# Patch embedding: high and low parts stacked on 98 rows, two rounded-fp32 products in place of one fp32 product over 49 rows

### What is the reference?

```python
patches = x.reshape(B, n, p, n, p).transpose(0, 1, 3, 2, 4).reshape(B, n * n, p * p)
h = jnp.einsum('bnd,ed->bne', patches, W) + b + pos
h = jnp.concatenate([h, txt], axis=1)
# attention, on layernorm(h)
q, k, v = src @ Wq.T + bq, src @ Wk.T + bk, src @ Wv.T + bv
row_mask = (q[:, :, 0] != 0) & (k[:, :, 0] != 0)
scores = jnp.einsum('bid,bjd->bij', q, k) * scale     # masked rows: -1e9
prob = jax.nn.softmax(scores, axis=-1)                # masked rows: 0
h = h + jnp.einsum('bij,bjd->bid', prob, v) @ Wo.T + bo
# experts: routing from the mean over tokens, top 2 of 8, gelu, weighted sum, then layernorm
h = h + ffn(layernorm(h))
```

### What does the change do?

The image is split into a rounded high part and the remainder; both stand side by side, so that one transpose turns 98 columns (high 49, low 49) instead of 49. The weight `Wt` is loaded twice, side by side, so that its transpose has the same 49 rows twice; it is split into `wt_hi` and `wt_lo` of 98 rows. The embedding is then two fp32r matmuls over 98 rows, patches times `wt_hi` plus patches times `wt_lo`, in place of one fp32 matmul over 49 rows. To make room, `c_row` and `mask` keep two batches in place of eight, and `ones` and `wtT` move to buffers that live only at the start; two small buffers of ones take their place later.

```diff
+KD = 2 * PD
...
-        imp = sb("imp", [P, 2, SIDE, PD], F32, wl)
...
-        wt_sb = sb("wt_sb", [P, DH, PD], F32, wl)
+        wt_sb = sb("wt_sb", [P, DH, 2, PD], F32, wl)
...
+        imp = sb("imp", [P, 2, SIDE, 2, PD], F32R, wl)
...
-        wtT = sb("wtT", [PD, D], F32, ph)
-        pst = sb("pst", [PD, CW], F32, ph)
+        wt_hi = sb("wt_hi", [KD, D], F32R, ph)
+        wt_lo = sb("wt_lo", [KD, D], F32R, ph)
+        pst = sb("pst", [KD, CW], F32R, ph)
...
         def image_views(g):
 
-            return (imp[:, g].rearrange("p j (r k) -> p j r k", r=PATCH),
+            return (imp[:, g, :, 0, :].rearrange("p j (r k) -> p j r k", r=PATCH),
+                    imp[:, g, :, 1, :].rearrange("p j (r k) -> p j r k", r=PATCH),
                     img[:, g, :].rearrange("p (r j k) -> p j r k", r=PATCH, j=SIDE))
...
-            sp.dma_start(wt_sb[:], Wt.rearrange("(h p) k -> p h k", p=P)).then_inc(ld_w, 16)
+            for twice in range(2):
+                sp.dma_start(wt_sb[:, :, twice, :], Wt.rearrange("(h p) k -> p h k", p=P)).then_inc(ld_w, 16)
...
+            pool.wait_ge(im_hi[1], 1)
+            hi, lo, raw_img = image_views(1)
+            pool.tensor_tensor(lo, raw_img, hi.bitcast(F32), ALU.subtract).then_inc(im_act, 1)
...
             act.wait_ge(ld_img[1], 16)
-            act.activation(*image_views(1), ACT.Copy).then_inc(im_act, 1)
+            hi, lo, raw_img = image_views(1)
+            act.activation(hi, raw_img, ACT.Copy).then_inc(im_hi[1], 1)
...
             dve.wait_ge(ld_img[0], 16)
-            dve.tensor_copy(*image_views(0)).then_inc(im_dve, 1)
+            hi, lo, raw_img = image_views(0)
+            dve.tensor_copy(hi, raw_img).then_inc(im_hi[0], 1)
+            dve.wait_ge(im_hi[0], 1)
+            dve.tensor_tensor(lo, raw_img, hi.bitcast(F32), ALU.subtract).then_inc(im_dve, 1)
...
-            dve.tensor_copy(wtT[:], ps[0:PD, 5, 0:D]).then_inc(su_wtt, 1)
+            dve.tensor_copy(wtT[:], ps[0:KD, 5, 0:D])
+            link(dve.tensor_copy(wt_hi[:], ps[0:KD, 5, 0:D]))
+            dve.tensor_tensor(wt_lo[:], ps[0:KD, 5, 0:D], wt_hi[:].bitcast(F32), ALU.subtract).then_inc(su_wtt, 1)
...
-                dve.tensor_copy(c_row[0:r, bass.ds(t, 1)], vf[0:r, j % 2, D + 2:D + 3]).then_inc(v_info, 1)
+                dve.tensor_copy(row_at(c_row, b, c, j, r), vf[0:r, j % 2, D + 2:D + 3]).then_inc(v_info, 1)
...
-                    m = turn(ps[0:PD, g % 4, k * P:(k + 1) * P], imp[:, g // GPI, j, :], P)
+                    m = turn(ps[0:KD, g % 4, k * P:(k + 1) * P],
+                             imp[:, g // GPI, j].rearrange("p a k -> p (a k)").bitcast(F32), P)
...
             def embed(c, j, bank):
-                m = pe.matmul(ps[:, bank, 0:D], pst[:, j * P:(j + 1) * P], wtT[:], start=True, stop=True)
-                m.then_inc(h_ready, 1)
+                pe.matmul(ps[:, bank, 0:D], pst[:, j * P:(j + 1) * P], wt_hi[:], start=True, stop=False)
+                pe.matmul(ps[:, bank, 0:D], pst[:, j * P:(j + 1) * P], wt_lo[:], start=False, stop=True
+                          ).then_inc(h_ready, 1)
```

More of the change, by code:

```diff
@@ L70, in build @@
         ident = sb("ident", [P, P])
-        ones = sb("ones", [P, P])
+        one_col = sb("one_col", [P, 1])
         half_neg = sb("half_neg", [P, TC])
@@ L89, in build @@
         wl = ExitStack()
-        img = sb("img", [P, 2, PATCH * IMG], F32, wl)
-        imp = sb("imp", [P, 2, SIDE, PD], F32, wl)
         wq_sb = sb("wq_sb", [P, DH, D], F32, wl)
@@ L99, in build @@
         bbc = sb("bbc", [P, 2, DH, P], F32, wl)
-        wt_sb = sb("wt_sb", [P, DH, PD], F32, wl)
+        wt_sb = sb("wt_sb", [P, DH, 2, PD], F32, wl)
         bt_row = sb("bt_row", [P, D], F32, wl)
+        wtT = sb("wtT", [KD, D], F32, wl)
+        ones = sb("ones", [P, P], F32, wl)
+        imp = sb("imp", [P, 2, SIDE, 2, PD], F32R, wl)
+        img = sb("img", [P, 2, PATCH * IMG], F32, wl)
         wl.close()
@@ L132, in build @@
         smax = sb("smax", [P, TC, 6], F32, ph)
-        mask = sb("mask", [P, NB * NT], F32, ph)
+        mask = sb("mask", [P, 2 * NT], F32, ph)
         q_zero = sb("q_zero", [P, 2], F32, ph)
-        c_row = sb("c_row", [P, NB * NT], F32, ph)
+        c_row = sb("c_row", [P, 2 * NT], F32, ph)
         ph.close()
@@ L148, in build @@
         small = sb("small", [NB, 16, NE], F32, ff)
+        ones_r = sb("ones_r", [NB, P], F32, ff)
         top_i = sb("top_i", [NB, NE], U32, ff)
@@ L198, in build @@
         im_act = sem("im_act")
+        im_hi = [sem(f"im_hi{g}") for g in range(2)]
         pt_ready = sem("pt_ready")
@@ L241, in build @@
         acc_done = sem("acc_done")
+        r_ones = sem("r_ones")
         r_pe = sem("r_pe")
@@ L325, in patches, with row_at @@
             first = b * NT + NIT // 2
-            return Z[0:PD, bass.ds(first, NIT // 2), :].rearrange("p t d -> p (t d)")[:, lo:lo + n]
+            return Z[0:KD, bass.ds(first, NIT // 2), :].rearrange("p t d -> p (t d)")[:, lo:lo + n]
         def w2_at(W, b, k):
             return W[:, bass.ds((b % 2) * TOPK + k, 1), :, :].rearrange("p o q d -> p (o q d)")
+        def row_at(X, b, c, j, r):
+            return X[0:r, bass.ds((b % 2) * NT + c * TC + j, 1)]
         def xT_at(X, b, h, lo, n):
@@ L339, in image_views @@
         def image_views(g):
-            return (imp[:, g].rearrange("p j (r k) -> p j r k", r=PATCH),
+            return (imp[:, g, :, 0, :].rearrange("p j (r k) -> p j r k", r=PATCH),
+                    imp[:, g, :, 1, :].rearrange("p j (r k) -> p j r k", r=PATCH),
                     img[:, g, :].rearrange("p (r j k) -> p j r k", r=PATCH, j=SIDE))
         def patch_views(g):
-            src = ps[0:PD, g % 4, :].rearrange("p (j b i) -> p b i j", j=4, b=NB // 2)
+            src = ps[0:KD, g % 4, :].rearrange("p (j b i) -> p b i j", j=4, b=NB // 2)
             b0 = (g // GPI) * 4
@@ L437, in _ @@
             pool.memset(ones[:], 1.0).then_inc(c_zero, 1)
+            pool.memset(one_col[:], 1.0)
             pool.memset(half_neg[:], -0.5).then_inc(c_zero, 1)
@@ L448, in _ @@
                                pattern=[[-1, P]], channel_multiplier=1).then_inc(c_ident, 1)
-            pool.wait_ge(ld_w, 16 * 12)
+            pool.wait_ge(im_hi[1], 1)
+            hi, lo, raw_img = image_views(1)
+            pool.tensor_tensor(lo, raw_img, hi.bitcast(F32), ALU.subtract).then_inc(im_act, 1)
+            pool.wait_ge(ld_w, 16 * 13)
             for n, which in enumerate((0, 2)):
@@ L522, in make_x2b @@
                                        ).then_inc(x2b_ready, 1)
+            pool.memset(ones_r[:], 1.0).then_inc(r_ones, 1)
             pool.wait_ge(ld_ffn, 32)
@@ L744, in link @@
                 dve.wait_ge(su_v, step[0])
-            dve.wait_ge(ld_w, 16 * 12)
+            dve.wait_ge(ld_w, 16 * 13)
             dve.wait_ge(c_zero, 9)
@@ L837, in low_v @@
                 dve.wait_ge(v_info, 3 * t + 2)
-                dve.tensor_scalar(mask[0:r, bass.ds(t, 1)], vf[0:r, j % 2, D + 1:D + 2], 0.0, qz, ALU.not_equal, ALU.mult
+                dve.tensor_scalar(row_at(mask, b, c, j, r), vf[0:r, j % 2, D + 1:D + 2], 0.0, qz, ALU.not_equal, ALU.mult
                                   ).then_inc(v_info, 1)
@@ L852, in shift @@
                 r = nrows(c, j)
-                cr = c_row[0:r, bass.ds(t, 1)]
+                cr = row_at(c_row, b, c, j, r)
                 dve.wait_ge(v_info, 3 * (t + 1))
@@ L872, in mask_sum @@
                 dve.wait_ge(rinv_done, t + 1)
-                dve.tensor_tensor(smax[0:r, j, 5:6], mask[0:r, bass.ds(t, 1)], smax[0:r, j, 4:5], ALU.mult
+                dve.tensor_tensor(smax[0:r, j, 5:6], row_at(mask, b, c, j, r), smax[0:r, j, 4:5], ALU.mult
                                   ).then_inc(rs_done, 1)
@@ L1141, in _ @@
                     j = (g % GPI) * 4 + k
-                    m = turn(ps[0:PD, g % 4, k * P:(k + 1) * P], imp[:, g // GPI, j, :], P)
+                    m = turn(ps[0:KD, g % 4, k * P:(k + 1) * P],
+                             imp[:, g // GPI, j].rearrange("p a k -> p (a k)").bitcast(F32), P)
                 m.then_inc(pt_ready, 1)
-            pe.wait_ge(ld_w, 16 * 12)
+            pe.wait_ge(ld_w, 16 * 13)
             for ho in range(DH):
@@ L1152, in _ @@
             for h in range(DH):
-                m = pe.transpose(ps[0:PD, 5, h * P:(h + 1) * P], wt_sb[:, h, :], ident[:])
+                m = pe.transpose(ps[0:KD, 5, h * P:(h + 1) * P], wt_sb[:, h].rearrange("p a k -> p (a k)"), ident[:])
             m.then_inc(su_pe, 1)
@@ L1280, in sum_tokens @@
                 for h in range(DH):
-                    m = pe.matmul(ps[:, 0, h * NB + b:h * NB + b + 1], acc[:, b, h * P:(h + 1) * P], ones[:, 0:1],
+                    m = pe.matmul(ps[:, 0, h * NB + b:h * NB + b + 1], acc[:, b, h * P:(h + 1) * P], one_col[:],
                                   start=True, stop=True)
@@ L1368, in _ @@
             pe.wait_ge(r_v, 6)
```

(5 more changed lines are left out.)

### Where does the old version spend its time?

How to read it: one execution, slowest core, us unless ns; L and a number is a source line. 1 busy time by engine, 2 the same in 40 slices (tenths; PEclk the granted TensorE clock), 3 DMA queues, 4 the chain that set the end, 5 groups by cost and what they waited for, 6 DMA issues and landing times.

```text
span 1222.0 us, 27760 instructions
## 1 busy us (share of the span) xinstructions
PE 1152.4 (94%) x8062; PEld 1113.5 (91%) x8062; DVE 931.6 (76%) x2390; ACT 567.7 (46%) x1174; POOL 460.5 (38%) x937
## 2 busy tenths in 40 slices
PE   7789999999999999999999998499999999999998
PEld 6679989999989999899899998499999999999998
DVE  4758878878778787788788754568788888878885
ACT  2333434433434333334343432476666656667652
POOL 3313434433333434333344333334344344424432
PEclk9689989999999999999999999699999999999999
DMA  5000000000000000000000000412130303113000
GB/s 153 1 1 1 2 1 0 0 1 0 0 1 0 1 1 1 1 1 0 1 0 0 1 1 1 151 27 85 35 97 26 93 21 101 56 59 101 26 21 29
DMA packets 38843, 33.59 MB, mean 27 GB/s; under 512 B 12195, under 2 KB 34419, under 8 KB 38771
## 3 DMA queue, kind: packets, MB, share of 16 engines
q1 hardware_dynamic: 38771, 32.86, 8.7%
HBM read 23.83 MB, written 9.02 MB: 27 GB/s over the span
## 4 chain that ended last, share of the span: by engine, by line
PE 59%; DVE 20%; issue 10%; ACT 5%; DVEq 2%; POOL 1%; DMA 1%; SPq 1%; ACTq 0%; POOLq 0%
PE ps L1192 22%; PE ps L1263 18%; PE ps L1406 11%; PE ps L1132 5%; DVE xn L800 3%; DVE yb L1030 2%; PE ps L1197 2%; ACT gel L693 2%; ACT PT_hi L618 1%; DVE h_lo L1006 1%; DVE PT_lo L926 1%; DVE zs L885 1%; DVE st L888 1%; POOL x2s L521 1%; DVE yb L1025 1%
## 5 line engine op out<-in xcount | busy, mean ns | idle before, releaser
L1263 PE MATMUL ps<-V_hi,PT_hi 128*128 (+5 forms) x648 | 189.1, 292 | 0.0
L1263 PE MATMUL ps<-V_lo,PT_hi 128*128 (+5 forms) x648 | 186.8, 288 | 0.0
L1263 PE MATMUL ps<-V_hi,PT_lo 128*128 (+5 forms) x648 | 186.6, 288 | 0.0
L591 ACT ACTIVATE probs<-ps,smax 128x1101 f32<-128x1101 f32 (+1 forms) x72 | 85.0, 1181 | 212.9 <-DVE smax L860 212.9
L1406 PE MATMUL ps<-w_hi,h_hi 128*128 (+3 forms) x576 | 169.1, 294 | 8.3 <-DVE h_lo L1006 8.3
L693 ACT ACTIVATE gel<-ps,b_cur 128x384 f32<-128x384 f32 (+1 forms) x192 | 106.5, 555 | 124.4 <-PE ps L1192 76.3
L1406 PE MATMUL ps<-w_lo,h_hi 128*128 (+3 forms) x576 | 162.0, 281 | 0.0
L1406 PE MATMUL ps<-w_hi,h_lo 128*128 (+3 forms) x576 | 161.9, 281 | 0.0
L1192 PE MATMUL ps<-xT_hi,G_hi 128*128 (+3 forms) x432 | 149.8, 347 | 1.3 <-DVE G_lo L845 1.3
L1192 PE MATMUL ps<-xT_lo,G_hi 128*128 (+3 forms) x432 | 143.5, 332 | 0.0
L1192 PE MATMUL ps<-xT_hi,G_lo 128*128 (+3 forms) x432 | 143.4, 332 | 0.0
(11 more groups left out here) (179 smaller groups left out, 2876.8 us busy)
## 6 DMA issues: line engine op xcount, KB each, us to landing
w_raw<-in_L_ffn_W SPq DMA_DIRECT2D x32, 512.0 KB, 5.7
out<-yb SPq DMA_DIRECT2D x64, 128.0 KB, 1.7
b_raw<-in_L_ffn_b SPq DMA_DIRECT2D x16, 128.0 KB, 5.9
img<-in_x SPq DMA_DIRECT2D x2, 784.0 KB, 5.4
posb<-in_L_tok_pos SPq DMA_DIRECT2D x1, 1024.0 KB, 8.8
Z<-in_txt SPq DMA_DIRECT2D x1, 616.0 KB
out<-yb SPq DMA_DIRECT2D x8, 77.0 KB
wq_sb<-in_L_attn_Wq SPq DMA_DIRECT2D x1, 256.0 KB, 6.2
```

What stands on the lines that cost most here:

```text
L591: act.activation(probs[0:r, 0:S].rearrange("p (a b) -> p a b", b=SW), scores[0:r], ACT.Exp, bias=smax[0:r, j, 2:3], scale=SCALE, accum_out ...
L1263: m = pe.matmul(ps[0:r, OB, 0:D], PT[0:kr, kt, 0:r], v_at(V, b, kt, kr), start=(n == 0), stop=(n == 3 * NT - 1))
```

### What were the times without the change?

| what | value |
|---|---|
| median of three runs (lowest to highest) | 1221.49 us (1220.01 to 1224.14) |
| profiled execution: own time, span | 1223.77 us, 1222.0 us |
| granted TensorE clock, mean of the span | 0.965 |
| TensorE busy | 1152.4 us, 94% |
| DVE busy | 931.6 us, 76% |
| ScalarE busy, GpSimd busy | 567.7 us (46%), 460.5 us (38%) |
| chain that ended last, by engine | PE 59%, DVE 20%, issue 10%, ACT 5% |
| chain, by line | L1192 22%, L1263 18%, L1406 11%, L1132 5%, L1197 2% |

### What happened to the run time?

The kernel now needs 1.6% less time.

The changed kernel takes 1202.45 us (median of four runs, 1199.34 to 1204.66) against 1222.45 us (four runs, 1220.01 to 1224.14; the first three are those of the table ahead of the prediction): a ratio of 0.9836, 95% interval 0.9806 to 0.9866.

The account below looks back on a forecast made before the run. TensorE was taken to set the pace in the attention loop. A loop saving of 10.5 us less 1.5 us lost at the start made 9 us faster, 1212.5 us, 8 in 10 between 1206 and 1219.

Parts of the forecast that it names:

- the rows were put at nothing: Loop embedding: matmuls over 98 rows in place of 49 were expected to cost nothing.
- the clock was put on the wrong side: Wait for PT_lo: stretched, it brings a slow attention product after all seven waits, 1.7 us each; about 1230 us; slower 0.07.
- The price of the product: Loop embedding: fp32 tile 0.52 us, rounded pair 0.24; 0.28 us saved a tile, 15.7 us over 56 tiles.
- 5 us for what does not count: Loop: 3 us off for the first third of seven passes, 2 more for places where DVE takes over.
- the prediction's 10.5: Attention loop: the saving left of 15.7 us after the 3 us and 2 us taken off.
- the prediction charged 1.5 us: Start: loss from the subtraction (perhaps 1.7 us), one more load and two DVE weight steps, much hidden behind the load.

### Why was the prediction wrong: the direction was right, the rows were put at nothing, and the clock was put on the wrong side?

The main cause of the 20 us is the embedding inside the attention loop, in two parts that were told apart by undoing each alone. The changed kernel took 1202.45 us. With the embedding in plain fp32 over the 98 stacked rows it took 1211.16 us: the rounded product is worth 8.7 us. With the rounded products kept, but only 49 of the 98 rows used, it took 1213.98 us: the height of the operands is worth some 11.5 us. Both are rough, as the kernels were timed at different times: by their shares of the kernel before, timed beside each, they are 9 and 16 us. The prediction (1212.5 us, range 1206 to 1219) had only the first.

**That 98 rows in place of 49 cost nothing, and so do nothing for the time, was the step that failed.** They gain. Between matmuls of 128 rows a group of 49-row embeddings is entered and left with a break: from the last score to the second attention matmul, 1.39 us with 49 rows and 1.00 us with 98, the same two rounded products. In plain fp32 it was 1.98 and 1.59 us. That is 0.39 us in each of 21 groups (three in each of seven passes of the loop), 8 us of TensorE time that the prediction did not name. In passes in which the granted clock stays at 1.00 the rows take 0.6 to 0.7 us off a pass (87.0 to 86.4 in plain fp32, 86.2 to 85.55 rounded), 4 to 5 us in seven passes; the rest of the 11.5 us came with more passes at a lower clock and a later start of the loop's first softmax (67.31 us against 65.13), for which no mechanism is shown. A hint stood in the kernel before: the last score started at 459.14 us and the embedding at 459.41, a step of 0.27 us where the scores before it followed at 0.16 to 0.17. That the rows and not the data type make this step was seen only when each was changed alone (0.27 us with rounded products on 49 rows, 0.17 with plain fp32 on 98). The Trainium skill, TensorEngine Tiling (Array Packing), Key Properties, says that a change of the tiling mode drains TensorE; the trace agrees with such a drain (0.27 us in place of 0.17 on the way in), but shows no mode by name.

**The price of the product was too high, and that the loop's plain gain fits is luck.** The prediction took 0.28 us a tile (0.52 less 0.24). The runs show 0.20 (0.59 us for three tiles, on either height). On the other side it took off 5 us for what does not count (15.7 less 5 is 10.7, where it wrote 10.5), and about twice as much did not: in the first third of each pass nothing was gained. There TensorE waits in passes 2 to 7 for `PT_lo`, the low part of the transposed probabilities, and this wait grew from 1.27 to 1.76 us; a new wait for the exponential, 0.8 us at most, followed. Put together, an estimate from these figures: 0.20 us x 56 tiles + 0.39 us x 21 groups = 19.4 us less work for TensorE, of which 1.45 us x 7 passes = 10.2 us are seen in shorter passes where the clock stays up. That meets the prediction's 10.5, but 4 to 5 us of it are the rows that it had at nothing; the product alone shortens a pass by 0.8 to 0.9 us, 5.5 to 6 us in seven.

**The clock was put on the wrong side.** The prediction saw that the attention product took 4.92 us in place of 3.24 behind the wait for `PT_lo`, and feared that a longer wait would bring this into every pass. The wait did become longer, and the slow passes became fewer: the granted clock fell to half behind the wait in 4 of 6 passes before and in 2 of 6 after, one profiled execution of each. Together with the first pass this is 5.9 us of the 20.1 by which the two executions differ. Two runs show what it hangs on. The kernel before, with 11 idle matmuls put into the wait, had no slow pass (six of 86.89 to 87.05 us) and took 1217.94 us, 0.9977 of before (0.9960 to 0.9994): without the wait there is no fall, though the 49 rows and their breaks are still there. And the changed kernel with 49 of the 98 rows used had its mean granted clock down at 0.960 to 0.970 (ten runs), from 0.971 to 0.976 (four runs). Over all traces with the wait left open, 16 of 24 passes with 49 rows had a fall and 2 of 12 with 98 rows. In these falls the granted clock goes from 1.00 to 0.50, from 2.4 to 1.2 GHz, and the 27 matmuls behind the wait paid 1.5 us (4.73 us, changed kernel) and 1.7 us (4.92 us, before) in the passes looked at. That fewer falls come with 98 rows is shown for these traces, and the mean clocks go the same way. How the rows bring it about is not shown. It is not by a shorter wait: falls came behind waits of 1.27 to 1.82 us, and none behind others of 1.36 to 1.78 us. The breaks that are gone, and the other moments at which the waits come when passes are shorter, are two ways that nothing here tells apart.

The Trainium skill, TensorE: Matmul & The Clock Gate, describes in its section "A second HAM failure mode: psum-queue depth-cycling" that in another kernel frequent small idle times of TensorE between groups of matmuls made its clock swing between the two levels. The traces agree in kind: a wait of 1.27 us was followed by the 4.92 us product.

**The start cost nothing, where the prediction charged 1.5 us.** The subtraction (1.79 us) and the second load are there, but the first batch's embedding begins at 27.52 us in both traces: the delay was hidden, as the larger part was expected to be. The first exponential of the softmax then came 4.0 us earlier (65.13 against 69.09 us); TensorE's granted clock was higher on the way (0.78 and 0.79 from 20 to 40 and from 40 to 60 us, against 0.62 and 0.67). These 4 us are not shown to come from the change. With the kernel before and TensorE's gap ahead of the weight set-up filled with transposes of no use, the first exponential came at 65.5 us and the clock fell at 24 us all the same, and that kernel's time could not be told from before (0.9987, 0.9963 to 1.0011). The changed start gave 65.1, 65.8 and 67.3 us in three kernels that have it, the old one 67.6, 69.0 and 69.1 in three others. How much of it returns is left open.

### What carries over to other kernels?

Before a small product is priced, look at the start of the matmul ahead of it and of the one behind it: if the steps there are longer than among their neighbours, the breaks on both sides belong to its price, here 0.39 us a group for 49 rows among 128, beside 0.71 us of work (six matmuls on 98 rows). It is not any change of height: 98 and 77 rows among 128 had no such break. Stacking two halves to fill the rows can then be worth as much as the cheaper data type: 11.5 us against 8.7 here. And where TensorE waits for a microsecond or two in each pass, ask what the matmuls behind the wait cost at either level of the clock; a few matmuls that do nothing but fill the wait bought 3 us.

### What did the runs show of the hardware that was not expected?

- Products of 49 rows among products of 128 cost 0.39 us a group, in fp32 and in rounded fp32 alike; products of 98 rows (starts 0.17, then 0.12 us apart) and of 77 rows (0.12 us) did not.
- Behind a wait of TensorE of 1.3 to 1.8 us the granted clock was at half, but not each time: in 16 of 24 passes with 49-row embeddings around the wait, in 2 of 12 with 98 rows, and in none of 6 with the wait filled. The length of the wait did not decide it.
- At the start the granted clock fell at about 24 us although TensorE was kept at work from 15.5 to 17.3 us, where it had stood still before.
